# First two token groups projected, normalised and routed between the last two heads' scores; gate transpose and closing normalisation moved

## The diff under test

The projections of the first two groups (`project(0)`, `project(1)`) all stand in head 62, the second to last, with the attention's fixed row two steps earlier, at s = 5 and not 7. Group 0 is transposed and routed in head 63, group 1 transposed at its last step and its router product placed behind `ffn_up(0, 0)`. VectorE's and GpSimd's parts of both groups move with them, and VectorE copies the transposed tokens of group 1 in place of ScalarE. In every feed-forward group `gates_tr` stands behind block 6 and not 7, ScalarE's copy of the gates behind block 7 and not 8. For groups above 1 the closing normalisation (`finish`) of the group before stands behind block 8 and not 5.

```diff
@@ -606,18 +606,20 @@
                         products()
 
                     if g == NB * NH - 2:
-                        if s == 7:
+                        if s == 5:
                             fixed_row()
-                        if s in (8, 10, 12, 14):
-                            project(0, s // 2 - 4)
+                        if 6 <= s < 10:
+                            project(0, s - 6)
+                        if s >= 12:
+                            project(1, s - 12)
                     if g == NB * NH - 1:
-                        if s in (9, 11, 13, 15):
-                            project(1, (s - 9) // 2)
-                        if s == 10:
+                        if s == 3:
                             pe.wait_ge(c_done, 1)
                             x1_tr(0)
-                        if s == 14:
+                        if s == 6:
                             router(0)
+                        if s == 15:
+                            x1_tr(1)
 
             def ffn_up(G, c):
                 i = G * NBLK + c
@@ -632,6 +634,7 @@
 
             pe.wait_ge(w_split, 2)
             ffn_up(0, 0)
+            router(1)
             for i, late in sorted(PV_LATE.items()):
                 pe.wait_ge(e_done, entry(NB * NH - 1, 8 + late[-1]) + 1)
                 for k in late:
@@ -683,12 +686,12 @@
                         ffn_down(G - 1, c)
                     if 0 < G < NG - 1 and c < GT:
                         project(G + 1, c)
-                    if c == 7:
+                    if c == 6:
                         gates_tr(G)
-                    if G < NG - 1:
-                        if c == (8 if G else 5):
+                    if 0 < G < NG - 1:
+                        if c == 8:
                             x1_tr(G + 1)
-                        if c == (11 if G else 8):
+                        if c == 11:
                             router(G + 1)
             pe.wait_ge(silu_done, NG * NBLK)
             pe.wait_ge(hid_done, NG * NBLK)
@@ -797,6 +800,11 @@
                 dve.wait_ge(x1t_full, G + 1)
                 dve.tensor_copy(x1Tb[:], flipped).then_inc(x1t_b, 1)
 
+            def x1t_copy(G):
+
+                dve.wait_ge(x1t_b, G + 1)
+                dve.tensor_copy(x1T[:, G, :], flipped).then_inc(x1t_r, 1)
+
             def add_logits(G):
                 dve.wait_ge(logit_full, G + 1)
                 dve.tensor_reduce(logit[:], logits.rearrange("p t a e -> p t e a"), AX.X,
@@ -810,8 +818,6 @@
                     m = 8 * g + u + LEAD
                     if m < NB * NH * KT:
                         row_max(m % 2, m // KT % 2, m % KT, m + 1)
-                    if g == NB * NH - 1 and u == 0:
-                        sums_and_moments(0)
                     if u == 1 and g:
                         copy_out(g - 1, (g + 1) % 2, 1, False)
                     if u == 2 and g:
@@ -823,17 +829,22 @@
                         dve.wait_ge(c_full, 1)
                         dve.tensor_copy(crow[:], row_c).then_inc(c_done, 1)
                         dve.wait_ge(c_done, 1)
+                        sums_and_moments(0)
+                    if g == NB * NH - 2 and u == 7:
+                        normalise(0)
                     if g == NB * NH - 1 and u == 3:
-                        normalise(0)
+                        x1tb_evac(0)
+                        x1t_copy(0)
+                        sums_and_moments(1)
+                        add_logits(0)
+                    if g == NB * NH - 1 and u == 7:
+                        normalise(1)
                     if u == 5:
                         copy_out(g, g % 2, 0, g < 2)
-            x1tb_evac(0)
-            dve.wait_ge(x1t_b, 1)
-            dve.tensor_copy(x1T[:, 0, :], flipped).then_inc(x1t_r, 1)
-            add_logits(0)
+            x1tb_evac(1)
+            x1t_copy(1)
             copy_out(NB * NH - 1, 1, 1, False)
             reciprocals(NB * NH - 1, 1)
-            sums_and_moments(1)
 
             def up(G, c):
                 i = G * NBLK + c
@@ -907,9 +918,8 @@
                 for c in range(NBLK):
                     up(G, c)
                     if c == 0:
-                        if G:
+                        if G > 1:
                             add_logits(G)
-                        if G > 1:
                             ends(G - 2)
                     if 1 <= c <= 5:
 
@@ -919,14 +929,16 @@
                             if G * ROUTE_STEPS + step:
                                 dve.wait_ge(rt, G * ROUTE_STEPS + step)
                             route(step).then_inc(rt, 1)
-                    if c == 5 and G > 1:
+                    if c == 6 and G == 0:
+                        add_logits(1)
+                    if c == 8 and G > 1:
                         finish(G % 2, G - 1, 0, GT)
-                    if G < NG - 1:
-                        if G and c == 4:
+                    if 0 < G < NG - 1:
+                        if c == 4:
                             sums_and_moments(G + 1)
-                        if c == (6 if G else 1):
+                        if c == 6:
                             normalise(G + 1)
-                        if c == (9 if G else 6):
+                        if c == 9:
                             x1tb_evac(G + 1)
             ends(NG - 2)
             finish(0, NG - 1, 0, GT)
@@ -1023,12 +1035,12 @@
                         act.activation(sig1[:], logit[:], ACT.Tanh, scale=0.5).then_inc(tanh_done, 1)
                     if G == 0 or c:
                         silu_block(G, c)
-                    if c == 8:
+                    if c == 7:
                         act.wait_ge(gate_full, G + 1)
                         if G:
                             act.wait_ge(gate_stored, G * 16)
                         act.activation(gate_t[:], projected[0:NE * GT, 0:P], ACT.Copy).then_inc(gate_t_done, 1)
-                    if G < NG - 1 and c == (9 if G else 6):
+                    if 0 < G < NG - 1 and c == 9:
                         act.wait_ge(x1t_b, G + 2)
                         act.activation(x1T[:, (G + 1) % 2, :], flipped, ACT.Copy).then_inc(x1t_r, 1)
 
@@ -1119,10 +1131,10 @@
                 pool.tensor_tensor(rstd2[:, first:end], var2[:, first:end], power[:, first:end],
                                    ALU.pow).then_inc(rstd2_done, 1)
 
+            rsqrt1(0)
             scale(NB * NH - 2, 0)
-            rsqrt1(0)
+            rsqrt1(1)
             scale(NB * NH - 1, 1)
-            rsqrt1(1)
             for G in range(NG):
                 if G > 1:
                     rsqrt2(G - 1, 0, GT)
```

## The computation

```python
# cut from the reference
def attn(x):
    q, k = _apply_rope(*map(split_heads, (x @ Wq.T + bq, x @ Wk.T + bk)))
    scores = jnp.einsum('bhqd,bhkd->bhqk', q, k) * scale
    out = jnp.einsum('bhqk,bhkd->bhqd', jax.nn.softmax(scores, -1), split_heads(x @ Wv.T + bv))
    return out.transpose(0, 2, 1, 3).reshape(B, S, NUM_HEADS * HEAD_SIZE) @ Wo.T + bo
def ffn(xf):
    shared = jax.nn.silu(xf @ shared_w1.T) * (xf @ shared_w2.T) @ shared_w3.T
    scores = jax.nn.sigmoid(xf @ router_w.T)
    _, top_idx = jax.lax.top_k(scores + expert_bias, TOP_K)
    gates = scores * jax.nn.one_hot(top_idx, N_EXPERTS).sum(axis=-2)
    h1, h2 = jnp.split(jnp.einsum('td,ehd->teh', xf, w12), 2, axis=-1)
    h = jax.nn.silu(h1) * h2 * gates[:, :, None]
    return shared + jnp.einsum('teh,edh->td', h, w3)
x = _layernorm(x + attn(x)); x = _layernorm(x + ffn(x))
```

## Where the time went without the edit

| what | value |
|---|---|
| median of the runs | 910.62 us |
| the profiled execution: time, span | 909.48 us, 907.7 us |
| TensorE matmul busy | 845.6 us (93%) |
| VectorE busy | 812.5 us (90%) |
| ScalarE busy | 708.9 us (78%) |
| GpSimd busy | 629.6 us (69%) |
| TensorE busy, 691 to 700 us | 7.00 of 9.00 us |
| TensorE busy, 700 to 710 us | 8.98 of 10.00 us |
| TensorE busy, 735 to 840 us | 105.00 of 105.00 us |
| TensorE busy, 880 to 898 us | 16.88 of 18.00 us |

### Profiler output for the unedited kernel

One profiled execution on the slowest core, in us unless ns is written; L12 is line 12 of the kernel. 1 busy time (PEld: TensorE's weight loads), 2 busy tenths in 40 slices (PEclk: granted clock), 3 DMA queues, 4 the chain that ended last, 5 costly groups with the idle time before them and its releaser, 6 DMA issues.

```text
span 907.7 us, 20858 instructions
## 1 busy us (share of the span) xinstructions
PE 845.6 (93%) x7993; PEld 525.6 (58%) x8121; DVE 812.5 (90%) x1221; ACT 708.9 (78%) x1397; POOL 629.6 (69%) x399
## 2 busy tenths in 40 slices
PE   3799999999999999999999999999998999999996
PEld 1245555555555555555555555555556788888885
DVE  5989999999999999999999999999995777778874
ACT  2489999999999999999999999999987333333330
POOL 2788888877888888887788888887551454434445
PEclk9999999999999999999999999999999999999998
DMA  5253223333232222333322222223202233332133
GB/s 165 54 155 84 60 60 68 71 75 71 61 71 60 59 60 61 69 73 74 68 67 64 60 60 59 66 65 77 66 14 59 95 94 106 107 88 77 65 102 116
DMA packets 70149, 68.66 MB, mean 76 GB/s; under 512 B 43426, under 2 KB 47778, under 8 KB 69922
## 3 DMA queue, kind: packets, MB, share of 16 engines
q1 hardware_dynamic: 70050, 67.32, 29.9%
HBM read 22.86 MB, written 2.23 MB: 28 GB/s over the span
## 4 chain that ended last, share of the span: by engine, by line
PE 57%; ACT 23%; DVE 10%; issue 4%; POOL 3%; DMA 1%; SPq 1%; ACTq 0%; POOLq 0%; DVEq 0%
ACT prob L996 15%; PE ring L436 15%; PE pE L558 15%; PE pO L464 9%; ACT qk_raw L960 7%; DVE nmax L741 5%; PE ring L629 4%; PE pE L629 4%; PE pE L664 4%; PE pO L664 3%; PE ring L523 1%; PE pE L444 1%; POOL qk_cos L1057 1%; DVE raw_w L842 1%; DMA qk_aug<-qk_aug 1%
## 5 line engine op out<-in xcount | busy, mean ns | idle before, releaser
L741 DVE TENSOR_REDUCE nmax<-ring 128x1 bf16<-128x1024 f32 x512 | 603.9, 1221 | 24.2 <-PE ring L436 24.1
L996 ACT ACTIVATE prob<-pE 128x512 bf16<-128x512 f32 x1024 | 555.5, 610 | 20.7 <-PE pE L558 10.2
L558 PE MATMUL pE<-qk_aug 128*128 128x512 bf16 x901 | 326.9, 381 | 29.4 <-ACT prob L996 17.4
L436 PE MATMUL ring<-qk_aug 128*128 128x512 bf16 x1019 | 307.6, 384 | 12.0 <-DMA qk_aug<-qk_rope 6.4
L464 PEld LDWEIGHTS pO<-vt,prob 128*128 128x128 bf16 x4096 | 198.4, 98 | 111.3 <-DVE o_sum L749 14.2
L464 PE MATMUL pO<-vt,prob 128*128 128x65 bf16 x4096 | 228.9, 194 | 0.6 <-DVE o_sum L749 0.4
L1057 POOL TENSOR_TENSOR qk_cos<-qk_raw,cos 128x1024 bf16<-128x1024 bf16 x62 | 131.6, 2124 | 16.8 <-DVE qk_rope L736 12.3
L558 PEld LDWEIGHTS pE<-qk_aug 128*128 128x128 bf16 x1024 | 94.7, 97 | 81.2 <-ACT prob L996 60.1
L436 PEld LDWEIGHTS ring<-qk_aug 128*128 128x128 bf16 x1024 | 88.0, 97 | 92.1 <-DVE nmax L741 29.1
L1068 POOL TENSOR_TENSOR qk_rope<-qk_cos,qk_swap 128x1024 bf16<-128x1024 bf16 x62 | 131.6, 2123 | 11.0 <-DMA qk_aug<-qk_aug 5.4
L1061 POOL TENSOR_TENSOR qk_swap<-qk_swap,sin 128x1024 bf16<-128x1024 bf16 x62 | 131.7, 2125 | 7.9 <-DMA qk_swap<-qk_raw 7.9
(11 more groups left out here) (154 smaller groups left out, 810.9 us busy)
## 6 DMA issues: line engine op xcount, KB each, us to landing
qk_swap<-qk_raw SPq DMA_DIRECT2D x128, 128.0 KB, 2.3
qk_aug<-qk_rope SPq DMA_DIRECT2D x128, 128.0 KB, 2.4
arena<-gates SPq DMA_DIRECT2D x64, 256.0 KB, 5.2
out_dram<-sum SPq DMA_DIRECT2D x7, 256.0 KB, 2.3
raw_w<-in_w_upT SPq DMA_DIRECT2D x4, 384.0 KB, 3.4
qk_aug<-nmax_t SPq DMA_DIRECT2D x64, 2.0 KB
xtok<-in_xtok SPq DMA_DIRECT2D x1, 1024.0 KB
qk_aug<-qk_aug SPq DMA_DIRECT2D x62, 2.0 KB, 1.9
```

What stands on the lines that cost most here:

```text
L436: mm = pe.matmul(ring[:, r, half * 512:half * 512 + 512], q_aug[:, par, h, q * P:q * P + P], k_aug[:, par, h, half * 512:half * 512 + 512] ...
L558: pe.matmul(pE[:, at % SLOTS, :], k_aug[:, par, h, kt * P:kt * P + P], q_aug[:, par, h, qh * HALF:qh * HALF + HALF], start=True, stop=True ...
L741: dve.tensor_reduce(nmax[:, hp, q:q + 1], ring[:, r, :], AX.X, ALU.max, negate=True).then_inc(max_done, 1)
L996: act.activation(prob[:, s % PBUF, :], pE[:, at % SLOTS, :], ACT.Exp, scale=SCALE).then_inc(e_done, 1)
```

## Measured

Run time went up by 1.4%.

The changed kernel takes 923.42 us (median of 4 runs, 921.48 to 923.74), the kernel before in the same session 910.34 us. The ratio is 1.0145, with a 95% interval of 1.0133 to 1.0157: slower by 13.1 us. I had forecast 915.7 us in a range of 912.5 to 918.2 us: the sign was right, the size far too small.

A forecast was written before the change was run, and what follows sets the result against it. It took the feed-forward part from group 1 on as bound by TensorE, group 0 by VectorE and ScalarE. 910.6 + 7.1 (gate transpose) - 1.5 (early groups) - 0.5 (end) = 915.7 us, range 912.5 to 918.2 us.

The forecast's parts named there:

- The step that failed: Feed-forward groups: routing's end is not moved, as the closing normalisation taken off block 5 came after it; no cost.
- The forecast's main term: Groups 1 to 6: the gate transpose behind block 6 makes TensorE wait for the routing; +7.1 us together.
- The 0.1 us added for the semaphore: Group 4's gate transpose: semaphore's delay raises TensorE's stop from about 1.0 us to about 1.1 us.
- A term that was too small: End of the kernel: group 7's gates come a block earlier, removing the 0.49 us wait for GpSimd's last product; -0.5 us.
- A term that was wrong: the early groups: Group 0 loses group 1's moments, normalisation and copies; net gain 1.5 us by the end of group 0.
- The payment ahead of it: Heads: fixed row's wait up to 2 us, head 62's projections starve the exponentials; heads end 1 to 2 us late.
- The gross gain of 4 us: Group 0: some 4 us of VectorE work taken out, before part is paid back ahead of it.

## Review

### Why the prediction was right in sign and wrong in size

**The step that failed.** The forecast gave the moved closing normalisation no cost, because on VectorE it came after the routing. With that move alone undone the kernel took 913.36 us, and with it 923.42 us. The other terms, for the gate transpose, the two early groups and the end of the kernel, were each off by some 2 us, and these errors partly cancel.

**The main cause, which the prediction did not have: a closing normalisation moved three blocks on held back a store, and the store stood ahead of the gate transfers in the sync engine's program.** From group 2 on the gates (the router's weights, sent through DRAM for GpSimd to multiply by) left 4.2 to 4.6 us after they were ready, where before they left within 0.1 us. With the two issues turned round, and nothing else, the kernel took 914.28 us and not 923.42, and lay 5.0 us and not 13.1 above the kernel before. With the normalisation put back instead it took 913.36 us. With only the normalisation moved (gate transpose at its old place) it took 916.96 us, and with the issues turned round in that kernel too, 909.97 us, as the kernel before (909.63 us beside it). So the queue's order is worth 7.3 us by itself and 8.1 us beside the other move. What the forecast said is true of VectorE's order. It missed who waits for the normalisation's result: a store, in a queue that other work shares.

**How the late gates cost time.** At the end GpSimd's gate products run into the last down-products: TensorE waits 0.73 us for each of three, and from the first of these down-products to the end it takes 22.9 us where it took 19.1 us before and 17.4 us with the gates sent first. In the middle groups GpSimd's products reach into the next group's routing. A routing step with two inputs takes 1.24 us beside a GpSimd product and 0.18 us alone. The routing ends later, and TensorE, which in these groups has no other slack, waits 1.54 to 1.95 us for it in groups 3 to 6; with the gates sent first all these waits are 0.79 us. In group 4 the last stretch of the routing is 1.16 us longer with the gates late, and the wait is longer by the same 1.16 us. That it is the collision that makes the routing late is read from the traces; no run took GpSimd's products away.

**The clock took a share of its own, in the profiled execution.** Behind the longest of these waits, 1.95 us, the granted clock was 0.51 for 3.3 us (1.2 GHz), and that group lost a further 1.55 us. Behind the waits at the end it was 0.50 for 3.0 us. With the gates sent first and all else as changed, the granted clock was 1.00 in both places. Waits of 1.81 and 1.66 us in later groups were not followed by the lower clock. The length of the wait alone does not decide it: ahead of the attention's fixed row all six kernels that have the early groups wait 1.86 or 1.87 us, with the same code up to there, and the granted clock then fell to 0.50 in four of the profiled executions and stayed at 1.00 in two, the changed kernel's among them. From the fixed row to the transpose of group 1's tokens it is 18.2 to 18.3 us in the four and 16.7 us in the two, so such a fall goes with 1.5 to 1.6 us more. What decides it stays open, and so does its share in the median of 923.42 us.

**The forecast's main term: right in mechanism, too large.** It said that the gate transpose, put behind block 6, waits for the routing, at 1.1 us in each of groups 2 to 6 and 1.4 us in group 1, 7.1 us in all. (Five times 1.1 is 5.5 and not the 5.7 us that the forecast adds.) With the closing normalisation back at its old place and the transpose moved, a group took 25.97 us against 25.15 us: 0.82 us each, 4.1 us from group 1's to group 6's transpose of tokens. Groups 0 and 1 together, against the kernel with neither move, lost 0.65 us (36.57 against 35.92 us from the transpose of group 1's tokens to that of group 2's), so the term measured 4.8 us. In group 1 the wait was 0.79 us and not 1.4. The distance between the routing's end and the old up-product, 1.0 us, was read off right. The 0.1 us added for the semaphore was 0.05 us (routing ended at 808.14, transpose at 808.19 us). The profile shows the wait as 0.79 us; why it is 0.2 us shorter than that distance stays open.

**A term that was too small, and that the changed kernel never got: the end.** I had given the earlier gates of the last group 0.5 us of gain. With the gate transpose moved and the queue in order, the stretch from group 6's transpose to the end took 910.6 - 863.40 = 47.2 us against 907.7 - 857.70 = 50.0 us: 2.8 us gained. Of this, 0.8 us are down-products that no longer wait and run closer, 0.9 us are a closing normalisation that no longer stands in front of the last group's, and 1.1 us come earlier, in group 7. In the changed kernel the gates were copied early but held back, and the same stretch took 53.9 us.

**A term that was wrong: the early groups.** The forecast had a net gain of 1.5 us from taking group 1's moments, normalisation and copies out of group 0. With only the early groups left of the change, the kernel took 910.17 us beside 909.32 us: a ratio of 1.0012 (1.0003 to 1.0022), no gain; a second kernel that has it, with the gates sent first and the normalisation moved, lay at 1.0002. The payment ahead of it came as foreseen: in the changed kernel TensorE waited 1.86 us for the last row maximum, eight projections held ScalarE up, and its last exponential ended at 696.74 us where it had ended at 694.76 us, 2.0 us later. The gross gain of 4 us did not come. VectorE's product of block 2 ended up at 701.88 us where it had been at 701.92 us, so the freed VectorE time bought back just the 2.0 us, and the following blocks keep VectorE's old pace of 1.14 us (a product and three routing steps), which the change does not touch. Where the clock falls behind the fixed row's wait, the payment is 1.5 to 1.6 us larger; the forecast had no such term.

**The sum.** Against the kernel before, each time beside its own runs, the early groups alone cost 0.9 us, with the gate transpose moved as well 4.0 us, with the normalisation moved in its place 7.6 us, and with both 13.1 us. So the transpose adds 3.2 us, the normalisation 6.8 us, and both together 12.2 us. These 2 us more than the two apart are hardly clear of the noise: each time's interval reaches 0.9 to 1.5 us to either side. The traces show two places where they can arise. From group 1's to group 6's transpose the changed kernel lost 9.5 us, the transpose alone 4.1 us and the normalisation alone 2.9 us; of the 2.4 us left, 1.55 us are the clock. And the end's 2.8 us of gain needs gates that leave early, which the held queue forbids.

Without the queue's part the change comes to 4.0 or 5.0 us above the kernel before, where the forecast had 5.1 us. That is in part luck: the main term was 2.3 us too high, the end's gain 2.3 us too low, and the early groups, forecast to gain 1.5 us, cost 0.9 us by one kernel and nothing measurable by another, which goes the other way.

### What to carry to other kernels

Before a piece of work is moved, follow its result to the engine that waits for it, and then ask what stands behind that wait in the same program: an issuing queue holds up everything after its first unmet wait, also transfers that have nothing to do with it. Where a transfer with a deadline shares a queue with a store that has none, issue the one with the deadline first; here that alone made the place of the normalisation free. A wait put into the stream of an engine without slack is priced at its length per round, here 0.79 us of wait for 0.82 us of time. A move made to bring something forward brings nothing where another move in the same change holds the result back.

### What the runs showed that I had not expected

- VectorE's small routing steps with two inputs (128x32) take up to 1.24 us beside a GpSimd product and 0.18 us otherwise, so when GpSimd works decides how long a chain of small steps on VectorE is.
- TensorE's granted clock fell to 0.51 behind a single wait in the middle of the busiest stretch (busy 0.25 of 2.20 us), and the 3.3 us at the lower level cost 1.55 us more, nearly as much as the wait.
- One and the same wait of 1.87 us, ahead of the fixed row, was followed by a granted clock of 0.50 in four profiled executions and by 1.00 in two, for a difference of 1.5 to 1.6 us.
